# First stage of a two-layer adapter kernel: eight output tiles share weight pieces, x in smaller chunks at first

## What was changed

The pieces shared over tiles now hold 8 tiles times one slice k (16 such pieces, and 16 of one tile times 8 slices after them), so the first stage starts with all 8 banks in use. The first four x chunks hold one slice (256 KB), the others two; as before, chunk i is requested when chunk i-2 has landed. In the opening, the weights of a turn are split before its x chunk. The gathers of pieces 2 to 5 each wait until the weights two gathers back have landed (`w0_first[i - 2]`) instead of for an x chunk. The sums of the first pairs, the splits of the low-rank A and its matmuls stand at new turns (the three tables). The first matmuls of the low-rank part, which use banks 6 and 7, wait until the first 8 tiles are summed.

```diff
-    FIRST_TILES = 4
+    FIRST_TILES = 8
+    SUMS_AT = {KT - 1: (0, 1), KT: (2, 3), KT + 2: (4, 5), KT + 3: (6, 7), KT + 5: (8, 9), KT + 7: (10, 11)}
+    A_AT = {12: 0, 14: 1, 22: 2, 23: 3, 24: 4, 25: 5, 26: 6, 27: 7}
+    H_AFTER = {21: 0, 22: 1, 23: 2, 24: 3, 25: 4, 26: 5, GP - 1: 6}
...
-    shared = KT // 2
+    shared = KT
...
-    x_chunks = [(0, 1), (1, 2)] + [(k, k + KX) for k in range(KX, KT, KX)]
+    x_chunks = [(k, k + 1) for k in range(4)] + [(k, k + KX) for k in range(4, KT, KX)]
...
-        if g in (shared - 1, shared):
-            return range((g - shared + 1) * 2, (g - shared + 2) * 2)
-        t, part = pieces[g]
-        return range(t, t + 1) if t is not None and part == PIECES - 1 else range(0)
+        return SUMS_AT.get(g, (pieces[g][0],) if pieces[g][0] in range(NT - BANKS0, NT) and pieces[g][1] == 1 else ())
...
-    def a_pair_at(g):
-
-        early = {shared - 3: 0, shared - 1: 1, shared + 3: 2}
-        return early.get(g, g // 4 if g % 4 == 1 and g // 4 > 2 else None)
+    def bank_of(t):
+
+        return t if t < FIRST_TILES else t % BANKS0
+
+    def bank_before(t):
+
+        return t - FIRST_TILES if t < FIRST_TILES + BANKS0 else t - BANKS0
...
-                if i >= 2:
+                if i > 1:
                     sp.wait_ge(x_loaded[i - 2], 16)
...
-                if 2 <= g < len(x_chunks) - 1:
-
-                    pool.wait_ge(x_loaded[g], 16)
+                if 2 <= g < 4 + RAW0:
+                    pool.wait_ge(w0_first[i - 2], 16)
...
-            for i in range(4):
+            x_hi_chunk(0)
+            w0_hi(0)
+            for i in range(1, 4):
+                w0_hi(i)
                 x_hi_chunk(i)
-                w0_hi(i)
             for g in range(GP):
-                if g + 4 < len(x_chunks):
-                    x_hi_chunk(g + 4)
                 if g + SLOTS0 < GP:
                     w0_hi(steps_until(g + SLOTS0) - 1)
-                if a_pair_at(g) is not None:
-                    a_hi(a_pair_at(g))
+                if g % 2 == 0 and g // 2 + 4 < len(x_chunks):
+                    x_hi_chunk(g // 2 + 4)
+                if g in A_AT:
+                    a_hi(A_AT[g])
...
             def add_h(q):
 
+                if q == 0:
+                    pe.wait_ge(x1_sum, FIRST_TILES)
                 pe.wait_ge(x1_ready, q + 1)
...
                 if t is None:
-                    pe.wait_ge(x_ready, x_until(2 * g + 1))
+                    pe.wait_ge(x_ready, x_until(g))
                 elif part == 0:
-                    pe.wait_ge(x1_sum, t - BANKS0 + 1)
+                    pe.wait_ge(x1_sum, bank_before(t) + 1)
...
-                if t is None and g < shared - 1:
-                    for place in range(KP):
-                        mm = w0_products(g, place % FIRST_TILES, place, 2 * g + place // FIRST_TILES)
...
-                if g > 1 and pair_done(g - 2) is not None:
-                    add_h(pair_done(g - 2))
+                if g in H_AFTER:
+                    add_h(H_AFTER[g])
```

More of the change, by code:

```diff
@@ L531, in sum_x1 @@
                 places = stage[:, B21:B22 + 1] if t % 2 else stage[:, B11:B12 + 1:B12 - B11]
-                halves = [ap.rearrange("p (h n) -> p h n", h=2) for ap in (banks[t % BANKS0][:], x_tile(t))]
+                halves = [ap.rearrange("p (h n) -> p h n", h=2) for ap in (banks[bank_of(t)][:], x_tile(t))]
                 dve.tensor_tensor(places, *halves, ALU.add).then_inc(x1_sum, 1)
@@ L627, in _ @@
                 ).then_inc(index_ready, 1)
-            for i in range(4):
+            x_lo_chunk(0)
+            w0_lo(0)
+            for i in range(1, 4):
+                w0_lo(i)
                 x_lo_chunk(i)
-                w0_lo(i)
             for g in range(GP):
-                if g + 4 < len(x_chunks):
-                    x_lo_chunk(g + 4)
                 if g > 0 and pair_done(g - 1) is not None:
@@ L639, in _ @@
                     w0_lo(steps_until(g + SLOTS0) - 1)
-                if a_pair_at(g) is not None:
-                    a_lo(a_pair_at(g))
+                if g % 2 == 0 and g // 2 + 4 < len(x_chunks):
+                    x_lo_chunk(g // 2 + 4)
+                if g in A_AT:
+                    a_lo(A_AT[g])
                 if g == 10:
@@ L679, in w0_products @@
             def w0_products(g, t, place, k, passes=((0, 0), (0, 1), (1, 0))):
-                bank = banks[t % BANKS0]
+                bank = banks[bank_of(t)]
                 for w_part, x_low in passes:
@@ L722, in _ @@
             mm.then_inc(zeros_used, 1)
[L725 to L735, removed]
+            for h in range(2):
+                tiles = range(h * FIRST_TILES // 2, (h + 1) * FIRST_TILES // 2)
+                pe.wait_ge(x_hi_done, x_until(0))
+                pe.wait_ge(w0_hi_done, steps_until(0, tiles[0]))
+                for t in tiles:
+                    w0_products(0, t, t, 0, ((0, 0),))
+                pe.wait_ge(x_ready, x_until(0))
+                for t in tiles:
+                    w0_products(0, t, t, 0, ((0, 1),))
+                pe.wait_ge(w0_ready, steps_until(0, tiles[0]))
+                for t in tiles:
+                    mm = w0_products(0, t, t, 0, ((1, 0),))
             mm.then_inc(w0_used, 1)
@@ L739, in _ @@
                 if t is None:
-                    pe.wait_ge(x_ready, x_until(2 * g + 1))
+                    pe.wait_ge(x_ready, x_until(g))
                 elif part == 0:
-                    pe.wait_ge(x1_sum, t - BANKS0 + 1)
+                    pe.wait_ge(x1_sum, bank_before(t) + 1)
                 pe.wait_ge(w0_ready, steps_until(g))
-                if t is None and g < shared - 1:
-                    for place in range(KP):
-                        mm = w0_products(g, place % FIRST_TILES, place, 2 * g + place // FIRST_TILES)
[L747 to L752, removed]
+                for place in range(KP):
+                    if t is None:
+                        mm = w0_products(g, place, place, g)
+                        if g == shared - 1 and place < FIRST_TILES - 1:
                             mm.then_inc(first_tile_done, 1)
-                else:
-                    for place in range(KP):
+                    else:
                         mm = w0_products(g, t, place, part * KP + place)
                 mm.then_inc(w0_used, 1)
-                if g > 1 and pair_done(g - 2) is not None:
-                    add_h(pair_done(g - 2))
+                if g in H_AFTER:
+                    add_h(H_AFTER[g])
             for i, (n, product, _, x_place) in enumerate(operands):
@@ L807 @@
     halves = np.concatenate([piece[:, :1] * 2, piece[:, :1] * 2 + 1], axis=1)
-    first_tiles = 4 * P
-    w0_first = L0_cond_weight[:, :first_tiles].reshape(-1, 4, P, kt // 2, 2, P).transpose(0, 3, 5, 4, 1, 2)
-    w0_rest = L0_cond_weight[:, first_tiles:].reshape(-1, nt - 4, P, parts, kp, P).transpose(0, 1, 3, 5, 4, 2)
-    w0_rows = [w.reshape(-1, n, P, kp * P) for w, n in ((w0_first, kt // 2), (w0_rest, (nt - 4) * parts))]
+    first_tiles = 8 * P
+    w0_first = L0_cond_weight[:, :first_tiles].reshape(-1, 8, P, kt, P).transpose(0, 3, 4, 1, 2)
+    w0_rest = L0_cond_weight[:, first_tiles:].reshape(-1, nt - 8, P, parts, kp, P).transpose(0, 1, 3, 5, 4, 2)
+    w0_rows = [w.reshape(-1, n, P, kp * P) for w, n in ((w0_first, kt), (w0_rest, (nt - 8) * parts))]
     within = np.concatenate([piece, halves, p, p % r], axis=1)
```

## The program it belongs to

```python
# x (8, 512, 2048) f32; one weight of 8 (2048 x 2048) is picked for each batch entry
w = weight[adapter_ids]
x = x + jnp.einsum('bsi,boi->bso', x, w)
# second layer: a shared W, a bias, and a low-rank part picked of 32
base_out = jnp.einsum('bti,oi->bto', x, W) + b
lora_h = jnp.einsum('bti,bir->btr', x, A)
lora_out = jnp.einsum('btr,bro->bto', lora_h, Bm)
x = x + base_out + lora_out * SCALING
```

## Baseline

| what | value |
|---|---|
| time, three runs | 359.72 us median, 356.89 to 380.59 |
| the profiled execution | 358.07 us; span of its slowest core (core 1) 356.3 us |
| spans of the eight cores | 353.1 to 356.3 us |
| mean granted clock of the cores | 0.994 to 1.000 |
| TensorE matmul busy, core 1 | 347.1 us (97%) |
| VectorE, ScalarE, GpSimd busy | 226.8, 126.8, 56.1 us |
| TensorE's wait in L683, core by core (0 to 7) | 3.5, 2.4, 1.3, 2.4, 2.1, 1.9, 1.9, 2.7 us |

### Its profile

The page is one execution under the profiler, slowest core; times in us unless marked ns, Lnnn a source line. Parts: engine busy times, 40 slices in busy tenths (PEclk is TensorE's granted clock), DMA queues, the critical chain, the costliest instruction groups (busy, mean ns, idle before and its releaser), DMA issues.

```text
span 356.3 us, 3986 instructions; the slowest of 8 cores (353.1 to 356.3 us)
## 1 busy us (share of the span) xinstructions
PE 347.1 (97%) x1510; PEld 285.8 (80%) x1510; DVE 226.8 (64%) x328; ACT 126.8 (36%) x174; POOL 56.1 (16%) x59
## 2 busy tenths in 40 slices
PE   7799999999999999999999999999999999999994
PEld 6588888888888888888888888888888887888883
DVE  2465425776345253342279999996679988987482
ACT  3444322434124141231242444554442434454410
POOL 3323212121211212121004004100000030050000
PEclk9989999999999999999999999999999999999999
DMA  5798542233313232323452586744352499962045
GB/s 156 260 298 275 155 118 68 98 80 112 114 63 101 78 118 77 102 66 112 147 177 88 144 225 165 156 121 133 123 177 88 126 225 285 216 132 51 2 106 132
DMA packets 13908, 48.72 MB, mean 137 GB/s; under 512 B 1696, under 2 KB 1824, under 8 KB 13760
## 3 DMA queue, kind: packets, MB, share of 16 engines
q1 hardware_dynamic: 9072, 30.50, 32.1%
q0 software_dynamic: 4816, 17.96, 16.5%
HBM read 44.26 MB, written 4.19 MB: 136 GB/s over the span
## 4 chain that ended last, share of the span: by engine, by line
PE 94%; DMA 3%; DVE 1%; POOL 1%; ACT 0%; issue 0%
PE bank L683 48%; PE bank L786 14%; PE bank L787 14%; PE bank L788 14%; DMA w_start<-w0T,index 3%; PE bank L694 2%; PE bank L703 1%; POOL w_start L385 1%; DMA rows_sb<-rows 1%; DVE w_lo L514 0%; ACT w_hi L437 0%; DVE c L591 0%; DVE index L623 0%
## 5 line engine op out<-in xcount | busy, mean ns | idle before, releaser
L683 PE MATMUL bank<-x_hi,w_hi 128*128 128x512 f32 x256 | 99.4, 392 | 2.4 <-DVE w_lo L514 2.4
L683 PE MATMUL bank<-x_lo,w_hi 128*128 128x512 f32 x256 | 99.1, 391 | 0.0
L683 PE MATMUL bank<-x_hi,w_lo 128*128 128x512 f32 x256 | 99.1, 391 | 0.0
L786 PE MATMUL bank<-w_hi,x_hi 128*128 128x512 f32 x224 | 87.4, 390 | 0.0
L787 PE MATMUL bank<-w_hi,x_lo 128*128 128x512 f32 x224 | 87.2, 389 | 0.0
L788 PE MATMUL bank<-w_lo,x_hi 128*128 128x512 f32 x224 | 87.1, 389 | 0.0
L462 ACT ACTIVATE w_hi<-w_raw 128x512 fp32r<-128x512 f32 x96 | 57.1, 626 | 79.4 <-PE bank L788 34.5
L575 DVE TENSOR_TENSOR w_lo<-w_raw,w_hi 128x512 fp32r<-128x512 f32 x96 | 62.9, 691 | 14.5 <-ACT w_hi L462 14.5
L514 DVE TENSOR_TENSOR w_lo<-w_raw,w_hi 128x1024 fp32r<-128x1024 f32 x28 | 34.3, 1224 | 50.7 <-ACT w_hi L437 50.7
L437 ACT ACTIVATE w_hi<-w_raw 128x1024 fp32r<-128x1024 f32 x28 | 29.6, 1058 | 88.4 <-PE bank L683 84.6
L683 PEld LDWEIGHTS bank<-x_hi,w_hi 128*128 128x128 f32 x256 | 48.4, 189 | 12.9 <-issue 2.8
(11 more groups left out here) (46 smaller groups left out, 180.7 us busy)
## 6 DMA issues: line engine op xcount, KB each, us to landing
w_raw<-w1T SPq DMA_DIRECT2D x16, 768.0 KB, 5.4
w_raw<-w1T SPq DMA_DIRECT2D x16, 512.0 KB, 5.5
y<-c SPq DMA_DIRECT2D x16, 256.0 KB, 5.4
x_raw<-xT SPq DMA_DIRECT2D x6, 512.0 KB, 6.9
bias<-bias SPq DMA_DIRECT2D x4, 256.0 KB, 8.4
x_raw<-xT SPq DMA_DIRECT2D x2, 256.0 KB, 4.5
x_last<-xT SPq DMA_DIRECT2D x1, 512.0 KB, 6.7
w_raw<-w0T,index POOLq DMA_INDIRECT x28, 4.4
```

Of the source, the lines that this page charges most:

```text
L683: mm = pe.matmul(bank[:], w0_split[g % SLOTS0][w_part][:, place], x_part(x_low, k), start=(k == 0 and not w_part and not x_low), stop=(k = ...
L786: pe.matmul(bank[:], x_hi, w_hi[:], start=new, stop=False, skip_group_check=goes_on)
```

## Forecast, written ahead of the run

TensorE was taken to bound the kernel; core 1's 356.3 us, less 2.4 idle and 1.3 lost clock, plus 0.5 remaining wait, gave 353.1, and 1.8 outside the span made 354.9 us, range 353.0 to 357.8.

## Measured

Run time went down by 0.59%.

The changed kernel took 0.9941 of the time of the kernel before (95% interval 0.9915 to 0.9966): about 2.1 us less, within 2%. In many executions of both kernels the cores of one die (four cores) or of both ran at a mean granted clock of 0.92 or less and took some 20 us more or longer; such cores are left out of all comparisons, what remains is called undisturbed, and only with them in does the changed kernel's median over its 21 executions stand at 375.82 us. Its 9 undisturbed executions took 354.7 to 358.05 us (median 356.18), and the 12 of the kernel before 356.8 to 359.72 us (median 357.55, so the two medians lie 1.4 us apart). The profiled execution took 355.38 us (358.07 before), its slowest core 353.6 us; the cores' spans are 351.3 to 353.6 us.

The account below looks back on a forecast made before the run.

Parts of the forecast that it names:

- TensorE bounds the kernel, and the change can only win idle time and lost clock in the opening: Whole kernel: TensorE busy 347.1 of 356.3 us, matmul number unchanged; winnable were a 2.4 us wait and 1.3 us of low clock.
- The second piece's weights land about 2 us earlier because less x is in flight beside them: Opening: 1.0 MB of x requested ahead instead of 1.5 MB, 1.4 to 1.9 us less; landing about 2 us earlier.
- A piece that needs half the x data, as a source of the gain: Opening: a piece needs 256 KB of x instead of 512 KB; no separate time was given.
- The weight split no longer stands behind an x split: Opening, second weight piece: its split no longer waits behind an x split; no separate time was given.
- No VectorE trouble when six pairs of adds are pressed together: Later in the first stage: about 41 us of VectorE work in 49, tight, but TensorE should not wait.
- The forecast of about 363 us as the way to slower: Crowded VectorE delays a split or bank release; TensorE waits some 3 us once or twice, clock halves; over 2% slower: 0.02.
- The sum: Core 1: 356.3 - 2.4 - 1.3 + 0.5 = 353.1 us, and 1.8 us outside the span: 354.9 us.
- the rest after the change: Opening, TensorE's wait for the second weight piece: some 0.5 us left, with no fall of the clock.
- Cores without a clock fall already end at 353.1 to 353.2 us: Other cores of the kernel before: they end at 353.1 to 353.2 us, with 1.1 to 2.7 us of such waits.

## Looking back

### Why the prediction was right in its direction and wrong in its size

The main cause of the gain is how the loads of the first 20 us are sized and gated, not the sharing of weights over eight tiles. Small x chunks alone bring the second weight piece in early (splittable at 12.88 us as the mean of the cores, 14.60 before), and gathers gated on weights send for the third piece at 9.6 us, where those gated on x left at 12.1 (at 11.1 with small chunks). With these two edits alone, in the old layout of 4 tiles, the mean span of the cores is 1.89 us under that of the kernel before; the whole change gives 1.34 us, which is not surely less, since single executions of one kernel scatter by as much. With the large x chunks put back into the change it is 0.17 us, with the old gates put back 0.81 us. ("Splittable" is the start of the high split of the second piece of weights; "gates" are the landings that a gather waits for before it is sent.)

- **TensorE bounds the kernel, and the change can only win idle time and lost clock in the opening: right.** All 1510 matmuls remain, and what was won lies before 25 us. The wait for the weights' low split fell from 2.15 us a core to 0.23 us in one profile and 0.99 us in another, while the wait for the very first weights grew from 0.13 us a core to 0.43 and 0.57.
- **The second piece's weights land about 2 us earlier because less x is in flight beside them: right, at 1.2 to 1.8 us.** The mean went from 14.60 to 12.85 and 13.37 us; with the large chunks back it was 14.98 us, and with only one x chunk in flight 12.18 us. By the Trainium skill, page "DMA: Bandwidth & Descriptors", section "Queues, rings and completion order", each DMA engine takes turns between the queues that have work for it; these runs agree, as less queued x let the gathered weights land 1.6 to 2.1 us sooner in the new layout. Whether the fewer bytes or the smaller size of a chunk does it, no run separates.
- **A piece that needs half the x data, as a source of the gain: wrong.** That is the part of the layout of 8 tiles. In the old layout of 4 tiles, small chunks and new gates gave the gain in full (1.89 us); in the new layout with the large chunks there was none (0.17 us).
- **The weight split no longer stands behind an x split: wrong as a gain.** The change with the old order had a mean span 1.75 us under before, no worse than with the new order. The new order alone, in the kernel before, made the cores 1.75 us longer: that kernel's second piece needs two slices of x as well, and TensorE waited 3.1 us a core for their low split.
- **The gates: left out of the prediction.** It has no term for the third piece. With the old gates in the changed kernel one core's third gather left at 14.36 us and its weights were splittable at 22.14; TensorE waited 4.5 us, the granted clock fell to 0.50, and that core ended at 357.5 us.
- **No VectorE trouble when six pairs of adds are pressed together: right.** No product of the first stage waited between 80 and 140 us in either profile. The forecast of about 363 us as the way to slower did not come.
- **The sum: the step that failed.** It took one core of one execution (356.3 - 2.4 - 1.3 + 0.5, and 1.8 us outside the span: 354.9 us) for the kernel; beside the median before of 359.72 that is a gain of 4.8 us, 1.3%. Measured were 0.6% (ratio 0.9941, interval 0.9915 to 0.9966), and 354.7 to 358.05 us with a median of 356.18. Two things were mis-sized. The starting point was some 2.2 us too high: 359.72 us was the longest of the 12 undisturbed executions of the kernel before, whose median is 357.55; from the profiled execution's own 358.07 us the sum promises 3.2 us. And the rest after the change was put at 0.5 us with no fall of the clock and a span of 353.1 us, but the slowest of eight cores decides: in the nine undisturbed executions of the changed kernel its span was 352.9 to 356.3 us, 354.4 in the median. The wait for the very first weights, for which the sum has no term, was part of that. In a second profile of the changed kernel one core could split them only at 10.86 us, idled 2.65 us, began real products at 11.63 where another began at 9.11, and ran at a clock of 0.62 and 0.52 from 12 to 16 us; it ended at 355.4 us, the other at 352.1. The change leaves two x chunks in flight beside those first weights. With only one, the first split began at 8.45 us at the latest on every core, and the ratio was 0.9887 (0.9816 to 0.9957), near the 0.987 that had been forecast for the change itself. That the missing gain lay there is likely, not shown: the two intervals overlap, though the mean spans, 3.09 and 1.34 us under before, lie 1.75 us apart where single executions of the change spread over 1.6 us.
- **"Cores without a clock fall already end at 353.1 to 353.2 us": misread.** Three cores did (2, 4 and 7). Cores 0 and 3 kept their clock at 1.00 in the opening too and ended at 355.1 and 355.0 us, after waits of 2.8 and 2.4 us for the second piece and another 0.7 us (core 0, third piece) and 0.8 us (core 3, second stage). So a core without the clock fall can be almost as slow as the ones with it.

On the clock, the trace of before shows the granted clock go from 1.00 to 0.50, 2.4 to 1.2 GHz, after TensorE had idled 2.4 us, and every core here that lost clock in an undisturbed opening had idled first. The Trainium skill, page "TensorE: Matmul & The Clock Gate", Part 1, has these two levels and ties the lower one to idleness; the rows agree. But a wait of 2.8 us on another core of the same profile cost no clock, so the price of a gap is its length plus, on some cores only, 1.3 us or more. That core, core 0 of the kernel before, by timeline and window:

```profile
17.45 0.47 PE L683 MATMUL bank<-x_hi,w_hi 128*128 128x512 f32 x1 [2.82 <-DVE w_lo L514]
```

```profile
18.00:20.00 2.00, 2.00 (x10) 1.68 (x9) 0.44 (x1) 0.00 (x0) 1.69 (x2) 1.00 1.07 320
```

Three things are open. A small wait appeared for the low-rank products at about 200 us: 0.2 to 0.8 us on one or two cores in five of the six profiles of the change and its variants, none before; with small chunks and new gates in the old layout one core had 0.3 us too, so the layout may not be its only cause. Whether the layout is worth anything at all is not shown: 1.34 us with it against 1.89 without, but with the old gates 0.81 against 0.29, and all these differences are within what single executions scatter. And the new gates were not run alone in the old layout; new layout and new gates together, with large chunks, brought 0.17 us.

### What to carry to other kernels

When a load-bound opening feeds a compute-bound kernel, size and gate the transfers before changing the tiling: ask what else is queued when the first operands are in flight, and gate each load on the stream that it belongs to. Test the parts of such a change one at a time, since here two small edits together held the whole gain and a third, the order of the splits, was a loss on its own. Forecast the slowest of the cores from the spread over all cores of the profile, not from one core's chain.

### What the runs showed that was not expected

- The very first 256 KB of weights, asked for at 2.8 to 3.6 us, could be split from 7.4 to 10.9 us on, depending on core and execution, with two x chunks in flight, and only from 7.9 to 8.5 us with one.
- An earlier landing can leave the kernel no faster: with small chunks alone the weights of piece 2 came 1.7 us sooner, and the kernel took 1.0045 (1.0007 to 1.0083) of the time before; waits of 1.2 to 2.9 us had come up one piece later on three cores.
- Where the clock fell with a gap, the loss was more than the gap: in the changed kernel with the old gates, on the core with the 4.5 us wait, the starts of the products came 6.9 us late in all by 29.4 us.
